# One of two tiles for squares becomes a third tile in the ring of z

## The diff under test

The two sizes below change. A tile of either kind is 128 x 1024 in bf16, so the memory used is the same. With NQ = 1 the square of a group waits until the group before it has been summed; with NZ = 3 the load of a z group waits for the add three groups back. The remaining lines of the diff remove branches on a flag ACC and add branches on flags PRE and HEAD, all of them False, with LAG = 0: the order of the instructions is the same.

```diff
-ACC = False
+PRE = False
+HEAD = False
+LAG = 2 if HEAD else 0
 NW = 5
 NX = 3
-NZ = 2
-NQ = 2
+NZ = 3
+NQ = 1
```

More of the change, by code:

```diff
@@ L190, in build_nc @@
         hl_ok = sem("hl_ok")
+        hs_ok = sem("hs_ok")
         o_out = sem("o_out")
+        yp_in = sems("yp_in", NG)
         ib_ok = sem("ib_ok")
@@ L209, in two, with y_early @@
             return t.rearrange("p (a c) -> p a c", c=C)
+        def y_early(g):
+            t = U[2 if g < NG // 2 else 0][:].bitcast(F32)
+            return t[:, g % (NG // 2) * G2:(g % (NG // 2) + 1) * G2]
         def both(row):
@@ L229, in build_nc @@
                     RING[(s, c, g)] = len(RING)
-        for c in (2, 3):
+        for c in ((2,) if PRE else (2, 3)):
             for g in range(NG):
                 RING[(4, c, g)] = len(RING)
+        YN = dict(RING)
+        for g in range(NG):
+            YN.setdefault((4, 3, g), len(YN))
         SQ = {}
@@ L269, in outs, with early_in @@
                 return [(4, 2, g), (4, 2, g + 1)] if g < NG else []
+            return []
+        def early_in(ls):
+            if END2 < ls <= END2 + NG // 2:
+                return [ls - END2 - 1]
+            if END2 + NG // 2 < ls:
+                k = NG // 2 + 3 * (ls - END2 - NG // 2 - 1)
+                return range(k, min(k + 3, NG))
             return []
@@ L343, in head_raw @@
                 p = c % 2
[L344 to L354, removed]
-                                         start=(k == 0), stop=(k == KT - 1))
[L356 to L367, removed]
@@ new lines, in head_raw @@
+                for g in range(NG + LAG):
+                    if g < NG:
+                        if g % 2 == 0:
+                            t.wait_ge(ux_in[c][g // 2], 16)
+                        for k in (2 * g, 2 * g + 1):
+                            for o in range(2):
+                                j = 2 * o + k // 16
+                                if c == 0 and k % 16 == 0:
+                                    t.wait_ge(w_in[j], 16)
+                                m = t.matmul(P[2 * c + o][:],
+                                             W[j][:, k % 16 * 128:(k % 16 + 1) * 128],
+                                             col(U[c], k), start=(k == 0), stop=(k == KT - 1))
+                                if c == 1 and k == 15:
+                                    m.then_inc(w_half, 1)
+                                if k == KT - 1:
+                                    m.then_inc(mm_unit, 1)
+                    if g >= LAG:
+                        n = SQ[(-1, c, g - LAG)]
+                        t.wait_ge(bg_a, n + 1)
+                        if HEAD and c == 0 and g - LAG == NG - 1:
+                            t.wait_ge(hs_ok, 1)
+                            t.matmul(psM[p][:], onesf[:], bgS[:], start=True, stop=True)
+                        for j in range(2):
+                            k = 2 * (g - LAG) + j
+                            if not (HEAD and c == 0):
+                                t.matmul(psM[p][:], onesb[:], col(U[c], k),
+                                         start=(k == 0), stop=(k == KT - 1))
+                            m = t.matmul(psE[p][:], onesb[:], col(sqb[n % NQ], j),
+                                         start=(k == 0), stop=(k == KT - 1))
+                        m.then_inc(hd_pe, 1)
@@ L565, in ring_y @@
             def ring_y(s, c, g, from_ring):
-                r = RING[(s, c, g)]
                 zt = zr[ZR[(s, c, g)] % NZ][:] if from_ring else grp(U[c - 2], g)
@@ L571, in ring_y @@
                 held(v.tensor_sub(two(zt), two(zt), both(mb[c % 2])))
[L572 to L581, removed]
                 settle()
@@ L584, in ring_y @@
                 settle()
-                v.wait_ge(xr_in[r % NX], 16 * (r // NX + 1))
-                v.tensor_add(xr[r % NX][:], xr[r % NX][:], zt).then_inc(y_ok, 1)
+                if (s, c, g) in RING:
+                    r = RING[(s, c, g)]
+                    v.wait_ge(xr_in[r % NX], 16 * (r // NX + 1))
+                    yt = xr[r % NX][:]
+                else:
+                    v.wait_ge(yp_in[g], 16)
+                    yt = y_early(g)
+                v.tensor_add(yt, yt, zt).then_inc(y_ok, 1)
             def square_sums(s, c, g, with_sum):
@@ L653, in vector_program @@
             v.memset(epst[:], EPS).then_inc(c_v, 1)
+            if HEAD:
+                for k in range(KT):
+                    if k % 4 == 0:
+                        v.wait_ge(ux_in[0][k // 4], 16)
+                    if k == KT - 1:
+                        settle()
+                        v.tensor_add(bgS[:], bgS[:], col(U[0], k)).then_inc(hs_ok, 1)
+                    else:
+                        settle()
+                        accumulate(bgS[:], col(U[0], k), k == 0)
             for c in (0, 1):
@@ L888, in gpsimd_program @@
                 x_load(1, b)
[L889 to L897, removed]
             first = max(FIRST, 1)
@@ L901, in gpsimd_program @@
                 weights(i)
-                if ACC and STEPS[i - 3][0] == 3:
-                    for o in outs(STEPS[i - 3][1]):
-                        add_out(*o)
                 if i < first + 16:
                     x_load(2 + (i - first) // 8, (i - first) % 8)
[L907 to L915, removed]
         def sync_program(y):
@@ L945, in load @@
                 r = RING[(s, c, g)]
[L946 to L952, removed]
                 if r >= NX:
@@ L962, in load, with early @@
                                 zd[0 if s < 3 else 1, c, g]).then_inc(zr_in[z % NZ], 16)
+            def early(g):
+                if g < NG // 2:
+                    y.wait_ge(mm_unit, UNIT_OF[("F", 2, OC - 1)] + 1)
+                else:
+                    y.wait_ge(y_ok, YN[(4, 2, NG - 1)] + 1)
+                y.dma_start(y_early(g), yd[3, g]).then_inc(yp_in[g], 16)
             def store(s, c, g):
+                y.wait_ge(y_ok, YN[(s, c, g)] + 1)
+                if (s, c, g) not in RING:
+                    y.dma_start(outd[c, g], y_early(g)).then_inc(o_out, 16)
+                    return
                 r = RING[(s, c, g)]
-                if ACC and s >= 3:
-                    return
-                y.wait_ge(y_ok, r + 1)
                 if s < 3:
                     y.wait_ge(bg_a, SQ[(s, c, g)] + 1)
-                tgt = yd[c, g] if s < 3 and not ACC else outd[c, g]
+                tgt = yd[c, g] if s < 3 else outd[c, g]
                 y.dma_start(tgt, xr[r % NX][:]).then_inc(xr_out[r % NX], 16)
             def ahead(s, c, g):
+                if (s, c, g) not in RING:
+                    return
                 r = RING[(s, c, g)] + NX - 1
@@ L1002, in sync_program @@
                         ahead(ss, c, g)
+                    if PRE:
+                        for g in early_in(ls):
+                            early(g)
                 keep(i + 1)
             for ss, c, g in LEFT:
+                if PRE and (c, g) == (3, 0):
+                    for k in range(NG):
+                        if all(k not in early_in(ls) for ls in range(OC + SKEW)):
+                            early(k)
                 store(ss, c, g)
                 ahead(ss, c, g)
+            if PRE:
+                y.wait_ge(o_out, 16 * NG)
             for k in range(NX):
-                y.wait_ge(xr_out[k], 16 * len(range(k, (4 * NG if ACC else len(RING)), NX)))
+                y.wait_ge(xr_out[k], 16 * len(range(k, len(RING), NX)))
         ZR = {}
```

## What the kernel has to compute

```python
def layer(x):                                  # x: 4 x 4096 tokens of 4096 features
    y = x + ln(ln(x) @ W.T + b)                # W is 4096 x 4096
    u = ln(y)
    p = top2_renormalised(softmax(u @ W_router.T))      # 8 experts
    h = einsum("td,erd->ter", u, lora_A)                # rank 16 per expert
    lora = einsum("ter,eor,te->to", h, lora_B, p) * 2
    return y + ln(u @ W_base.T + b_base + lora)
# ln: (v - mean) / sqrt(var + 1e-5), without scale or shift
```

## Where the time went without the edit

| what | value |
|---|---|
| time, two runs | 2025.97 and 2393.74 us (median 2209.85) |
| the profiled execution's own time | 2028.92 us |
| span of its slowest core | 2027.1 us |
| all cores, span | 2013.1 to 2027.1 us |
| TensorE busy | 1909.3 us (94%) |
| VectorE busy | 1001.8 us (49%) |
| ScalarE busy | 554.6 us (27%) |
| chain that ended last | PE 84%, DMA 9%, DVE 3% |

### Profiler output for the unedited kernel

The page is one execution under the profiler, slowest core; times in us unless marked ns, Lnnn a source line. Parts: engine busy times, 40 slices in busy tenths (PEclk is TensorE's granted clock), DMA queues, the critical chain, the costliest instruction groups (busy, mean ns, idle before and its releaser), DMA issues.

```text
span 2027.1 us, 25882 instructions; the slowest of 8 cores (2013.1 to 2027.1 us)
## 1 busy us (share of the span) xinstructions
PE 1909.3 (94%) x9224; PEld 867.4 (43%) x9224; DVE 1001.8 (49%) x1465; ACT 554.6 (27%) x782; POOL 167.8 (8%) x321
## 2 busy tenths in 40 slices
PE   6999999999999999999999999997999999999950
PEld 2444444444444444445444444443544444444420
DVE  0684456453365467662255557646234445512566
ACT  3522232221333333321333333322121111112110
POOL 2011100000000000000000000000000000011100
PEclk9999999999999999999999999998899999999975
DMA  9777797786567679964689989999559999744968
GB/s 153 130 137 134 134 176 162 164 179 161 168 207 230 211 168 218 236 142 76 122 200 224 220 180 224 241 233 236 122 124 238 239 242 254 229 147 152 317 230 282
DMA packets 118494, 387.24 MB, mean 191 GB/s; under 512 B 13408, under 2 KB 13408, under 8 KB 118368
## 3 DMA queue, kind: packets, MB, share of 16 engines
q0 software_dynamic: 45648, 170.84, 47.2%
q1 hardware_dynamic: 72720, 214.76, 32.0%
HBM read 390.43 MB, written 122.42 MB: 253 GB/s over the span
## 4 chain that ended last, share of the span: by engine, by line
PE 84%; DMA 9%; DVE 3%; issue 1%; ACT 1%; POOL 0%; SPq 0%; DVEq 0%; ACTq 0%; POOLq 0%
PE P_ L396 77%; DMA xr_<-yd 3%; DMA zr_<-zd 2%; DMA out<-xr_ 2%; PE psE_ L396 1%; DMA U_<-xT 1%; PE P_ L407 1%; DVE xr_ L586 1%; PE P_ L353 1%; DMA yd<-xr_ 1%; PE psM_ L432 1%; PE psM_ L363 1%; PE psE_ L365 1%; DVE U_ L615 1%; DVE U_ L613 0%
## 5 line engine op out<-in xcount | busy, mean ns | idle before, releaser
L396 PE MATMUL P_<-U_,w_ 128*128 128x512 bf16 x8000 | 1756.3, 380 | 3.3 <-DMA w_<-wF 2.0
L396 PEld LDWEIGHTS P_<-U_,w_ 128*128 128x128 bf16 x8000 | 783.9, 98 | 956.8 <-issue 21.5
L520 DVE TENSOR_TENSOR accS_<-accS_,zst_ 128x512 f32<-128x512 f32 x186 | 128.4, 690 | 389.8 <-ACT sqe_ L776 387.8
L775 ACT ACTIVATE zst_<-P_,bis 128x512 bf16<-128x512 f32 x192 | 131.2, 683 | 490.6 <-PE P_ L396 351.8
L571 DVE TENSOR_TENSOR zr_<-zr_,mb_ 128x1024 bf16<-128x1024 bf16 x96 | 66.2, 689 | 226.3 <-DMA zr_<-zd 225.1
L776 ACT ACTIVATE sqe_<-P_,bis 128x512 bf16<-128x512 f32 x256 | 174.3, 681 | 0.0
L533 DVE TENSOR_TENSOR accQ_<-accQ_,sqe_ 128x512 f32<-128x512 f32 x248 | 169.5, 683 | 0.0
L820 ACT CAST U_<-xr_ 128x1024 bf16<-128x1024 f32 x64 | 66.9, 1046 | 366.0 <-DVE xr_ L586 366.0
L775 ACT ACTIVATE U_<-P_,bis 128x512 bf16<-128x512 f32 x64 | 44.0, 687 | 371.0 <-PE P_ L407 327.2
L586 DVE TENSOR_TENSOR xr_<-xr_,zr_ 128x1024 f32<-128x1024 f32 x96 | 117.6, 1225 | 17.3 <-DVE zr_ L583 17.3
L872 POOL DMA_DIRECT2D w_<-wF x104 | 54.9, 528 | 717.7 <-PE P_ L396 309.1
(11 more groups left out here) (77 smaller groups left out, 533.9 us busy)
## 6 DMA issues: line engine op xcount, KB each, us to landing
w_<-wF POOLq DMA_DIRECT2D x104, 544.0 KB, 9.5
w_<-wA POOLq DMA_DIRECT2D x96, 512.0 KB, 8.3
xr_<-xT SPq DMA_DIRECT2D x64, 512.0 KB, 11.0
yd<-xr_ SPq DMA_DIRECT2D x64, 512.0 KB, 8.3
xr_<-yd SPq DMA_DIRECT2D x64, 512.0 KB, 9.0
out<-xr_ SPq DMA_DIRECT2D x64, 512.0 KB, 7.1
w_<-wsF POOLq DMA_DIRECT2D x48, 544.0 KB, 4.7
zd<-zst_ SPq DMA_DIRECT2D x96, 256.0 KB, 8.8
```

Of the source, the lines that this page charges most:

```text
L396: m = t.matmul(bank[:], wt[:, q * 128:(q + 1) * 128], col(U[c], k), start=(k == 0), stop=(k == KT - 1 and kind != "F"))
L520: held(v.tensor_add(tgt, tgt, src))
L775: a.activation(z, P[n % 4][:], AF.Identity, bias=b)
```

## Measured

The edit cost 1.0% of the run time.

The changed kernel is slower: 1.0105 of the time before, 95% interval 1.0078 to 1.0133, which is 21 us of 2029. The medians are 2049.84 us now (43 runs) and 2030.88 us before (42 runs); single executions of either kernel reach 2390 us or more when the cores of one die are disturbed, and the ratio leaves those out. The profiled executions took 2049.13 and 2028.92 us, 20.2 us apart.

A forecast was written before the change was run, and what follows sets the result against it. TensorE was taken to bound the kernel, busy for 94% of the span. The undisturbed 2025.97 to 2028.92 us plus 11 (10 us in the head, 0 to 3 us at a later wait) gave 2038 us, range 2025 to 2056.

The forecast's parts named there:

- The third z tile brings nothing: z loads: the relaxed wait is already met, so VectorE's 225.1 us of waiting for z and TensorE's 11.9 us wait stay.
- The head: Head, one square tile: TensorE idles 0.43 us a group on about 23 groups, 10 us, all on the path.
- the groups before the last wait for x: Head: earlier groups wait for x anyway, which hides the cost of the single square tile there.
- The later stages: After the head: ScalarE waits 0.4 us more per group for VectorE's sums, hidden by 14 us steps with spare banks.
- The one later wait: TensorE's 11.9 us wait in the second stage's sums: may lengthen by 0 to 3 us.
- The way to a loss over 2%: Head: new gaps let TensorE's clock fall to half, adding 39 us, giving 2077 us; chance 0.06.

## Afterwards

### Why the prediction was half right

The forecast was 11 us slower, 2038 us; it became 20 to 21 us slower, because of the single square tile alone. The direction, the place of the larger part and the idle third z tile were right. Two steps failed: the price of a group in the head was put too low, and the wait of the later stages was taken to be hidden, where it cost 8 us.

**The third z tile brings nothing: right.** The argument was that a z load is issued behind an x load that waits for one of three x tiles, after the store of the group two back, so the wait that a third z tile relaxes has always been met. The program bears it out: that store waits for the same count of adds as the z load behind it. VectorE's wait for z is 190 us before and 196 us after on the mean of the cores, and with the z ring put back to two tiles it is 197 and 194 us in two executions, at the same kernel time within the scatter.

**The head: right mechanism, too small.** The forecast was that with one tile the square of a group can start only after the sums of the group before, so that TensorE idles 0.43 us in each of some 23 groups, 10 us in all. The idle time was forecast exactly: the trace shows 0.43 us. But the cost of a group is not its idle time. A group went from 1.73 to 2.32 us, 0.59 more: a matmul takes 0.38 us from start to end, in a stream the next one starts 0.22 us after it, and at a gap the last one's remaining 0.16 us, counted as busy, lie on the path. The head became 13.3 us longer on the mean of the cores (86.6 to 99.9 us), and 23 groups at 0.59 us are 13.6. That these two agree so well is partly luck, since smaller effects go both ways. The forecast left out the groups before the last wait for x, as hidden by it, and that holds: the wait shrinks from 3.6 to 0.3 us (core 1). But the stretch at half clock behind it goes too: from 28 to 56 us the granted clock is 1.00 there where it was 0.94, an estimated 1.7 us gained (28 times 0.06). Against that, one group of the second chunk idles for 1.37 us instead of 0.24, on all cores, where ScalarE evacuates two banks between two squares. With one square tile in the head alone it ended at 99.2 us, and the kernel took 1.0083 of the time before. The repeated gap is of the kind that the Trainium skill ("Perfetto Trace Analysis", Identifying Performance Opportunities, Optimization Strategy) calls consistent bubbles, which can mean that there is no room for the next tile, by the number of buffers or their size; here 27 waits on one tile, 3 with two.

**The later stages: wrong.** The forecast was that ScalarE would wait 0.4 us more a group for VectorE and that steps of 14 us with spare banks would hide it, but for 0 to 3 us at one later wait of TensorE for the sums of squares. That took the steady state of a stage for the whole of it. At the start of the first stage VectorE is still normalising the head's chunks, and does not come to the squares for some 25 us. Two tiles let ScalarE put both squares down and go on to the evacuation behind them; one tile stops it for 26.0 us, and TensorE runs out of banks and waits 7.24 us instead of 1.11. That is 6.1 us, on every core, and the half clock behind the wait (0.51 in the next 3 us on core 1, 1.00 before) adds 2.0 us. With one tile only after the head, the head was as short as before (86.1 us) and the 7.24 us wait was there all the same, at 1.0044 of the time before; with one tile everywhere but the evacuation issued ahead of the squares, the wait was back at 1.11 us and the clock behind it at 1.00, at 1.0086. The one later wait, which stands in the third stage and not in the second as the forecast had it, went from 7.9 to 9.9 us on the mean of the cores; with 4 to 13 us on single cores that is no more than scatter.

**The clock: kept in the gaps, lost behind the wait.** The way to a loss over 2% was that the new gaps would hold TensorE's clock at half through the head. They did not: with a gap of 0.43 us in each 2.32 us the matmuls still started 0.22 us apart. In the head it fell in other places, as these windows of the kernel after show (core 4; window, length, busy us of PE, PEld, DVE, ACT and POOL, granted clock, DMA share, GB/s):

```profile
28.00:56.00 28.00, 22.25 (x94) 8.25 (x94) 0.00 (x0) 12.98 (x14) 0.00 (x0) 1.00 1.04 171
56.00:90.00 34.00, 26.41 (x150) 10.66 (x152) 23.95 (x37) 16.01 (x20) 1.07 (x2) 0.85 0.58 100
```

In the first window, nearly all of it such gaps, the clock is 1.00, and it is on all eight cores. In the second it is 0.85 (0.85 to 0.95 over the cores), where the kernel before had 0.95. The matmuls at half speed stand at 59.6 to 65 us, after the 4.2 us wait between the two chunks, which both kernels have, and at 75.9 to 79 us, behind 64 matmuls of one column each; the latter only three of the eight cores show. What no term of the forecast held is the clock after the head: the 2.0 us behind the wait of 7.24 us.

So the main cause is the single square tile, in two places: 13.3 us of turns between ScalarE and TensorE in the head, and 6.1 us of an evacuation held behind a blocked square, with 2.0 us of half clock behind it. Together that is 21.4 us, of the 20.3 us (slowest cores) to 22.8 us (mean of the cores) between the two traces. Each place was shown alone; what is left is within the scatter of single executions.

### What to carry to other kernels

Count a second buffer by what stands behind the blocked instruction in its engine's queue, and at the start of a stage, where the consumer is furthest behind, not by the steady pace: the block here was 0.4 us a group in the forecast and 26 us once. Add what the clock loses behind a wait: here 6.1 us more of waiting brought a further loss of 2.0 us at half speed. When two engines take turns on one tile, price a round by the whole loop (square, hand-over, sums) less the loop before, not by the idle time that a timeline shows. And before a buffer is added to a ring, ask which wait the load meets first: here the third z tile relaxed one that the store ahead in the same queue had already met.

### What was not expected of the hardware

A matmul stream with a 0.43 us gap in each 2.32 us kept the full clock for 20 us and more (granted clock 1.00 from 28 to 56 us, on all eight cores). Behind a wait of 7.24 us the granted clock was 0.50 to 0.54 for 3 us on all eight cores, and behind a wait of 1.11 us at the same place it was 1.00 on all eight. And 64 one-column matmuls (1.6 us) were followed by matmuls 0.43 us apart, at half speed, on three of the eight cores; on the other five, and on all eight before, where no gaps preceded them, the matmuls behind started 0.22 us apart. Why the cores differ stays open.
